# Start-up loads, the first maxima and the placing of scores in a fused attention and FFN kernel

### What is the reference?

```python
def reference(x, Wq, bq, Wk, bk, Wv, bv, ln_g, ln_b, Wo, bo, w_gate, w_up, w_down):
    # x: (8, 2048, 1024) float32
    xn = layernorm(x)
    q, k, v = xn @ Wq + bq, xn @ Wk + bk, xn @ Wv + bv        # 16 query heads, 4 key heads, 64 wide
    q = q.reshape(b, n, 4, 4, 64).transpose(0, 2, 3, 1, 4) / 8
    logits = einsum('bghnd,bmhd->bghnm', q, k)                # causal, -1e10 outside
    out = einsum('bghnm,bmhd->bghnd', softmax(logits), v)     # back to (b, n, 1024)
    s = layernorm(out) * ln_g + ln_b
    s = s @ Wo + bo
    # fp4_linear: both operands rounded to FP4 in blocks of 16 along the summed axis, then multiplied
    h = silu(fp4_linear(xn, w_gate)) * fp4_linear(xn, w_up)   # inner width 2816
    g = silu(fp4_linear(h, w_down))
    return x + s * g
```

### What was edited?

On the queue of SyncE, the first three weight tiles (512 KB each, until now issued by ScalarE on its own queue at the same moment) are issued right after the four pieces of x chunk 0. ScalarE instead runs a tiny Square before its first real one. TensorE issues the transpose of pair 0's maxima after six of the eight early scores and takes two of the eight inside projections; VectorE spreads these maxima ahead of its last two row maxima. The layer norm sums of chunk 1 are multiplied one projection earlier. Finally, for pairs of more than two blocks, scores are no longer dealt evenly to blocks: blocks 0 and 1 get one each (plus one where the block holds a projection), later ones more; in blocks 0 and 1 of pairs from 8 on that hold a projection one of two scores goes inside it, and the slots in a block are dealt anew. `place_pieces` works from the new placing.

```diff
--- before.py
+++ after.py
@@ -111,13 +111,25 @@
     if pair + 2 >= PAIRS:
         return []
     n, nb = n_steps((pair + 2) // NP), n_blocks(pair // NP)
-    return [(pair + 2, s) for s in range(b * n // nb, (b + 1) * n // nb)]
+    if nb == 2:
+        return [(pair + 2, s) for s in range(b * n // nb, (b + 1) * n // nb)]
+    fill = [blk - b + i in FILL for i in range(nb)]
+    room = [(1.0, 1.2, 2.2)[min(i, 2)] + fill[i] for i in range(nb)]
+    most = [(1, 1, 3)[min(i, 2)] + fill[i] for i in range(nb)]
+    if sum(most) < n:
+        most = [m + 1 for m in most]
+    got = [0] * nb
+    for _ in range(n):
+        i = min((i for i in range(nb) if got[i] < most[i]), key=lambda i: ((got[i] + 1) / room[i], i))
+        got[i] += 1
+    return [(pair + 2, s) for s in range(sum(got[:b]), sum(got[:b + 1]))]
 
 
 def score_places(blk):
 
     sc = scores_of(blk)
-    inside = sc[-1:] if len(sc) > 2 and blk in FILL else []
+    least = 2 if BLOCKS[blk][0] < NP or BLOCKS[blk][1] > 1 else 1
+    inside = sc[-1:] if len(sc) > least and blk in FILL else []
     front = sc[:len(sc) - len(inside)]
     return front, inside
 
@@ -136,10 +148,10 @@
 
     front = score_places(blk)[0]
     pair, b = BLOCKS[blk]
-    if pair >= NP and b == 0:
-        return front[:1], [], front[1:-1], front[-1:] if len(front) > 1 else []
-    if pair >= NP and b == 1 and blk - 1 not in FILL:
-        return [], front[:1], front[1:2], front[2:]
+    if pair >= NP and b == 1:
+        return [], front[:-1], front[-1:], []
+    if pair >= NP:
+        return front[:1], [], front[1:2], front[2:]
     return front[:1], front[1:-1], front[-1:] if len(front) > 1 else [], []
 
 
@@ -300,7 +312,8 @@
 H_V = {u: i + 1 for i, u in enumerate([v for v in QU if v[0] == "h"])}
 
 
-XUSE = [("N", 0), ("N", 1)] + [("S", p, s) for p in range(2) for s in range(4)] + [("M", 0)]
+XUSE = ([("N", 0), ("N", 1)] + [("S", 0, s) for s in range(4)] + [("S", 1, 0), ("S", 1, 1), ("M", 0)]
+        + [("S", 1, 2), ("S", 1, 3)])
 for _blk, (_pair, _b) in enumerate(BLOCKS):
     _front, _inside = score_places(_blk)
     XUSE += [("S", q, s) for q, s in _front]
@@ -575,6 +588,9 @@
             sp.dma_start(out=u_flat(k), in_=u_dram(k, False)).then_inc(u_in[k % 3], 16)
 
         load_x(0)
+        for n in range(3):
+            kind, c, o = WT[n]
+            sp.dma_start(out=W_t[n], in_={"K": wk_d, "Q": wq_d}[kind][o, :, :, :]).then_inc(w_in[n], 16)
         for dst, src in ((ident, ident_d), (tri_t, tri_d), (blk_t, blk_d), (bq_t, bq_d), (bk_t, bk_d),
                          (bv_t, bv_d), (g_t, g_d), (b_t, b_d), (bo_t, bo_d)):
             sp.dma_start(out=dst, in_=src).then_inc(c_in, 16)
@@ -883,15 +899,15 @@
         for n, g in enumerate(FIRST):
             if n < 3:
                 continue
-            if n == 4:
+            if n == 3:
                 ln_stats(1)
             if n >= 4:
                 evicted(FIRST[n - 4])
-            project(g, pj_bank(g), [])
+            project(g, pj_bank(g), [early.pop(0)] if n in (10, 13) else [])
             if n >= 8:
-                for _ in range(spread(8, 6, n - 8)):
-                    score(*early.pop(0))
-        max_rows(0)
+                score(*early.pop(0))
+            if n == 12:
+                max_rows(0)
         for g in FIRST[-4:]:
             evicted(g)
         logits(0)
@@ -1088,8 +1104,8 @@
                 squares(tk[1])
                 tk[1] += 1
 
-        for n in range(3):
-            load_w(n)
+        ac.wait_ge(cs_v, 2)
+        ac.activation(tr_t[:, 0:16], ones[:, 0:16], AF.Square)
         for L in range(2):
             for i in range(4):
                 square(L, i)
@@ -1100,8 +1116,9 @@
         for n, g in enumerate(FIRST):
             evict(g)
             if n >= 8:
-                for _ in range(spread(8, 6, n - 8)):
-                    keep(*first.pop(0))
+                keep(*first.pop(0))
+            if n + 1 in (10, 13):
+                keep(*first.pop(0))
             if n == 4:
                 follow(EARLY_FIRST)
             if n >= 8:
@@ -1402,8 +1419,9 @@
             row_max(p, s)
             if i == 3:
                 ve.drain()
+            if i == 5:
+                max_cols(0)
             pieces(EARLY_PIECES[i])
-        max_cols(0)
         for B in range(NBLK):
             pair, b = BLOCKS[B]
             front, inside = score_places(B)
```

### What does the profiler show before the change?

The page is one execution under the profiler, slowest core; times in us unless marked ns, Lnnn a source line. Parts: engine busy times, 40 slices in busy tenths (PEclk is TensorE's granted clock), DMA queues, the critical chain, the costliest instruction groups (busy, mean ns, idle before and its releaser), DMA issues.

```text
span 3337.3 us, 36173 instructions; the slowest of 8 cores (3315.8 to 3337.3 us)
## 1 busy us (share of the span) xinstructions
PE 3233.1 (97%) x12174; PEld 1845.4 (55%) x12174; DVE 1818.1 (54%) x2574; ACT 878.8 (26%) x1110; POOL 115.1 (3%) x229
## 2 busy tenths in 40 slices
PE   7899999999999999999999999999999999999999
PEld 3343433343333333356667777667777667776666
DVE  5665667666767767648889895740018200065000
ACT  1243453555446756431111111100001000010000
POOL 0011000000000000000000000000000000000000
PEclk9889999999999999999999999999999999999999
DMA  5321112201111012314443442431222322223332
GB/s 158 108 70 39 38 59 89 70 15 53 61 64 64 1 41 72 103 59 164 154 151 129 145 148 80 138 127 68 76 76 98 107 98 76 76 76 114 127 114 87
DMA packets 80275, 299.63 MB, mean 90 GB/s; under 512 B 9312, under 2 KB 9696, under 8 KB 73312
## 3 DMA queue, kind: packets, MB, share of 16 engines
q1 hardware_dynamic: 57184, 211.33, 19.0%
q10 hardware_dynamic: 17152, 50.34, 4.8%
q0 software_dynamic: 5760, 35.65, 3.1%
HBM read 241.71 MB, written 55.57 MB: 89 GB/s over the span
## 4 chain that ended last, share of the span: by engine, by line
PE 89%; ACT 4%; issue 2%; DVE 2%; DMA 1%; ACTq 1%; DVEq 1%; SPq 0%; POOLq 0%
PE ps L965 35%; PE ps L987 18%; PE ps L799 15%; PE ps L842 7%; PE ps L819 5%; PE ps L863 3%; ACT mem L1071 3%; PE ps L772 2%; PE ps L788 2%; PE ps L823 1%; ACT mem L1080 1%; PE ps L879 1%; DMA mem<-xT 0%; ACT mem L1050 0%; ACT mem L1027 0%
## 5 line engine op out<-in xcount | busy, mean ns | idle before, releaser
L965 PE MATMUL ps<-mem 128*128 128x512 f32 x2816 | 1212.8, 593 | 1.9 <-DVE mem L1302 1.9
L965 PEld LDWEIGHTS ps<-mem 128*128 128x128 f32 x2816 | 882.1, 313 | 332.3 <-issue 8.2
L987 PE MATMUL ps<-mem 128*128 128x512 f32 x1408 | 604.8, 592 | 0.0
L987 PEld LDWEIGHTS ps<-mem 128*128 128x128 f32 x1408 | 405.6, 288 | 198.3 <-issue 29.1
L799 PE MATMUL ps<-mem 128*128 128x512 f32 x1104 | 506.0, 610 | 1.5 <-ACT mem L1080 0.7
L1353 DVE TENSOR_REDUCE mem<-mem 128x2 f32<-128x1024 bf16 (+2 forms) x320 | 336.9, 1056 | 199.5 <-ACT mem L1071 187.7
L799 PEld LDWEIGHTS ps<-mem 128*128 128x128 f32 x1104 | 207.5, 193 | 273.1 <-issue 271.1
L1061 ACT ACTIVATE mem<-mem 128x1024 bf16<-128x1024 f32 (+3 forms) x132 | 134.5, 1019 | 776.7 <-DVE mem L1231 765.6
L1071 ACT ACTIVATE mem<-ps 128x1024 bf16<-128x1024 f32 (+2 forms) x320 | 287.0, 897 | 144.0 <-PE ps L772 125.9
L1450 DVE TENSOR_TENSOR mem<-mem,ps 128x512 f32<-128x512 f32 x88 | 60.2, 684 | 472.5 <-PE ps L965 468.3
L819 PE MATMUL ps<-mem 64*128 64x512 f32 (+3 forms) x1280 | 302.8, 550 | 12.1 <-DVE mem L1361 5.8
(11 more groups left out here) (89 smaller groups left out, 1650.5 us busy)
## 6 DMA issues: line engine op xcount, KB each, us to landing
mem<-wgq SPq DMA_DIRECT2D x88, 512.0 KB, 3.8
mem<-wuq SPq DMA_DIRECT2D x88, 512.0 KB, 4.7
mem<-wdq SPq DMA_DIRECT2D x32, 1408.0 KB, 6.2
mem<-wq ACTq DMA_DIRECT2D x32, 512.0 KB, 3.5
mem<-wo ACTq DMA_DIRECT2D x32, 512.0 KB, 3.6
mem<-wd POOLq DMA_DIRECT2D x8, 1408.0 KB, 8.2
wdq<-mem POOLq DMA_DIRECT2D x8, 1408.0 KB, 7.0
mem<-wg SPq DMA_DIRECT2D x16, 512.0 KB, 4.3
```

Source lines behind the costliest of these rows:

```text
L965: ins = pe.matmul(g_banks(gi)[:, w, :], by_tile(GW[gi % 2][:, w, :], 8)[:, :, i], XB[c % 2][:, i, :], start=(i == 0), stop=(i == 7))
L987: ins = pe.matmul(d_bank(di), w, hq[G_IX[c] % 2][:, i, :], start=(i == 0), stop=(i == NHC - 1))
```

### How long did it take before?

| what | value |
|---|---|
| time, median of 3 runs | 3338.92 us (3324.2 to 3418.05) |
| the profiled execution's own time | 3338.83 us |
| its span, slowest of 8 cores | 3337.3 us (the others from 3315.8) |
| TensorE busy | 3233.1 us (97%) |
| VectorE busy | 1818.1 us (54%) |
| ScalarE busy | 878.8 us (26%) |
| chain that ended last | TensorE 89%, ScalarE 4%, issue 2%, VectorE 2%, DMA 1% |

### What was expected?

TensorE was taken to bound the kernel, so only idle stretches ahead of 1400 us could go: 8 + 4 + 9 = 21 us, so 3318 us from 3339, range 3302 to 3334.

### Faster or slower?

New time over old: 0.9963, so close to no change.

In 22 runs of each kernel the median went from 3340.0 us to 3319.11 us. The ratio of the times is 0.9963, with a 95% interval of 0.9945 to 0.998: 0.4% faster.

A forecast was written before the change was run, and what follows sets the result against it.

The forecast's parts named there:

- three stretches of idle TensorE ahead of the FFN: Ahead of 1400 us: the start 8 us, the wait for pair 0's maxima 4 us, the pairs 9 us.
- x ahead of the weights: At the start: first projection moves from 33.68 us to about 26 us, 8 us less, with the table load inside this.
- its last 512 KB should land after 2.0 of 3.5 MB: Load of x chunk 0 at the start: with x first, its last piece lands at about 11 to 12 us.
- chain behind it keeps its length: Squares, sums, stats and applying between x's landing and the first projection: claimed to take as long as before.
- The wait ahead of the first logits: TensorE's 5.8 us wait for pair 0's maxima should mostly go; counted as 4 us, VectorE being the slower engine there.
- the 47 of the pairs: TensorE's waits in the pairs: 36.1 us for ScalarE to clear the score tile, 11.2 us ahead of the transposes.
- The scores in the pairs: Fewer scores in blocks 0 and 1, some inside projections: saves a quarter of 47 us, 9 us net.
- The feared crowding of ScalarE by three scores in a block: Chunks 2 and 3: late exponentials lose 0.2 us in each of 112 blocks, giving 3353 us; no separate chance given.
- the credit given to the inside projections: In the pairs: some scores inside projections share, with fewer scores in blocks 0 and 1, the saved quarter of 47 us.

### Why was the prediction right, and which of its terms were off?

The forecast was 3318 us with a range of 3302 to 3334; the median was 3319.11 us, down from 3340.0. Its claim that the gain comes from three stretches of idle TensorE ahead of the FFN, each by itself, held. The sum was forecast at 21 us, and cores without a clock disturbance went from 3319.4 to 3295.7 us, 23.7 less. The sum came out close because two misses went opposite ways: 3.7 us too much for the start, 5.9 too little for the first maxima.

That the time itself came within 1.1 us is luck on top of that. The 3339 us from which the forecast was taken held some 20 us of a stretch at a granted clock of 0.81 on one pair of cores, and so did 15 of 17 runs of the changed kernel. On a chip where neither kernel had that stretch the medians were 3324.95 and 3299.9 us, the second below the range.

**The main cause.** Two things give 19.5 of the 23.7 us: the first pair's maxima transposed and spread ahead of the last early scores (with this part alone in the kernel before a core took 9.9 us less), and fewer scores in the two short blocks of a pair, more in the long ones (9.6 us less alone). With the scores dealt evenly again, and all else as changed, a core took 3305.1 us instead of 3295.4. Loading x ahead of the weights gave 4.3 us alone. The parts add up (23.8 us one by one, 23.5 to 23.7 together), as one would expect where each takes idle time from TensorE, which is busy 97% of the span.

**x ahead of the weights: forecast 8 us, measured 4.3.** The forecast had x complete at 11 to 12 us, with the weights behind it on the same queue, and the first projection 8 us earlier. The step that failed is "its last 512 KB should land after 2.0 of 3.5 MB": that a load ahead on a queue is complete before those behind it move. The fourth piece was squared at a mean of 15.9 us, against 19.0 before, and 3.33 MB had moved by 15.5 us on one core where x is 2.10. With the weights issued only once x had landed, it was squared at 12.3 us, which shows the cause: the loads behind x took their share while x was under way. The Trainium skill, DMA: Bandwidth & Descriptors, "Two DMAs through the same engine are not ordered", says that "Nothing at all orders DMAs across the 16 engines"; by that rule a later load moves on some engines while an earlier one is unfinished on others, and the trace agrees with its 3.33 MB. Even with the weights held the first projection came only 1.9 us earlier (28.2 against 30.1) and the span was some 1 us shorter, because the sums of squares on TensorE then end last (a last square over at 13.9 us, the sums at 17.4): the forecast's "chain behind it keeps its length" would have failed next (from the fourth square to the first projection it was 14.7 us before, 14.2 in the changed kernel and 15.9 with the weights held).

**The wait ahead of the first logits: forecast 4 us, measured 9.9.** Here TensorE stood idle until VectorE had spread the maxima of the first pair. The forecast counted that one wait of 5.8 us, and took 4 of it because VectorE seemed the slower engine. The step that failed is this term: the stretch had three more waits for ScalarE's copies of scores, 4.8 us that the forecast had among the 47 of the pairs, and 10.8 us in all on a core at the full clock. With the transpose and the spreading moved ahead in the kernel before, 2.8 were left. Behind the 5.9 us of idleness the next matmuls ran at about half speed (a group of four took 2.08 us instead of 1.13, at a granted clock of 0.54 over the 10 us around it), which cost another 1.8 us and which the forecast had not. 8.0 + 1.8 is the measured 9.9 within 0.1.

**The scores in the pairs: forecast 9 us, measured 9.6.** Fewer scores in the two short blocks of a pair were to save a quarter of the 47 us in which TensorE waits there, 9 us net. The mechanism was right: the waits ahead of the transposes fell from 10.0 to 0.2 us and those for ScalarE's copy from 32.8 to 27.5 between 140 and 1450 us on one core. From the first values to the FFN TensorE was idle 13.7 us less on that core, more than a quarter of the 47, and yet the stretch was only 8.6 us shorter: the same matmuls were busy 5.1 us longer, for a reason that no run shows. So the size fits in part by luck. The feared crowding of ScalarE by three scores in a block, with exponentials late for the values, did not happen: the values' matmuls waited 0.1 us in all. The part of the credit given to the inside projections was not earned: with those and the new slots but an even dealing, the waits for the copy were 41.2 us and a core gained nothing.

**What moved the ratio.** The ratio of 0.9963 holds a second effect that the forecast had not: in 15 of 17 runs of the changed kernel a pair of cores spent a stretch at a granted clock of 0.81, about 20 us for such a core. On one chip neither kernel had it in any run, and there the same code gave 0.9924 (0.9909 to 0.9939). Of the kernel before, 6 of 14 times lay between 3335 and 3341 us, where such a pair would put them. Whether it comes with a chip only, or also more often with this kernel, stays open.

### What carries over to other kernels?

When a buffer is shared by several engines, place its uses by the room each stage has, not evenly; new slots inside a stage, with as many uses in each as before, only moved the wait from one user of the tile to the next. An idle stretch of 5.9 us on TensorE cost 1.8 us more than its length, as the matmuls behind it ran at the lower clock. Putting x first on its queue gave it a share of the bandwidth and not all of it (complete near 16 us, near 12 with the rest held back); before making it land sooner, look at what is next in the chain.

### What did the runs show of the hardware?

The stretch at 0.81 lies between TensorE's two levels (0.5 and 1 of 2.4 GHz). In the changed kernel's profiled execution, core 0 and then core 2, from 120 to 140 us:

```profile
120.00:140.00 20.00, 18.22 (x131) 7.67 (x133) 15.68 (x28) 11.95 (x19) 3.81 (x10) 0.81 0.60 187
```

```profile
120.00:140.00 20.00, 17.10 (x146) 7.45 (x145) 16.53 (x29) 11.03 (x18) 4.49 (x10) 1.00 0.56 185
```

Both run the same program. Core 0 held 0.81 from about 120 to 277 us and then went back to the full clock under load: TensorE was busy 5.00 of 5 us from 270 to 275 us, at 0.81, and 5.00 of 5 from 280 to 285, at 1.00. Cores 1, 4 and 5 ended late like it, while 2, 3, 6 and 7 did not. The Trainium skill, TensorE: Matmul & The Clock Gate, Part 1, describes a peak-current limit that takes a whole die to 13/16 of the clock once a third core of it runs dense matmuls, and holds it while the load lasts. 13/16 is the 0.81 of the rows; but here it took pairs of cores rather than a die, ended under load, and on one chip never came, so the measurement decides on those points.

It was also unexpected how exactly the parts added up: 23.8 us from three separate kernels, 23.5 to 23.7 together.
